# Latent attention: the order of scores, transposes, value products and side products in a step

**Profiler page.** How to read it: one execution, slowest core, us unless ns; L and a number is a source line. 1 busy time by engine, 2 the same in 40 slices (tenths; PEclk the granted TensorE clock), 3 DMA queues, 4 the chain that set the end, 5 groups by cost and what they waited for, 6 DMA issues and landing times. The chain is left out here.

```text
span 2307.8 us, 37934 instructions
## 1 busy us (share of the span) xinstructions
PE 2063.7 (89%) x11974; PEld 977.9 (42%) x11974; DVE 1614.0 (70%) x2431; ACT 1349.7 (58%) x2907; POOL 1079.1 (47%) x1225
## 2 busy tenths in 40 slices
PE   5848898898669999999999999999999999995597
PEld 2534585476423333333334333333333433432254
DVE  6887665956557777767777776777776777773644
ACT  5425773675117677666776776776766776673111
POOL 0727542833055555545555555555554555553000
PEclk8978899989769999999999999999999999997698
DMA  1001301030145766766766766667666676672000
GB/s 33 1 13 50 72 3 32 1 73 13 52 163 219 255 253 227 261 243 223 259 233 249 260 228 248 225 244 266 227 249 227 238 269 229 245 265 84 35 1 19
DMA packets 195082, 374.26 MB, mean 162 GB/s; under 512 B 11888, under 2 KB 156912, under 8 KB 193840
## 3 DMA queue, kind: packets, MB, share of 16 engines
q1 hardware_dynamic: 194864, 371.61, 45.2%
HBM read 182.82 MB, written 171.44 MB: 154 GB/s over the span
## 5 line engine op out<-in xcount | busy, mean ns | idle before, releaser
L1584 DVE TENSOR_REDUCE g.lowest<-g_score 128x1 f32<-128x1024 f32 x514 | 625.0, 1221 | 217.2 <-PE g_score L1553 214.6
L1598 ACT ACTIVATE g.probs<-g_score,g.lowest 128x1024 f32<-128x1024 f32 x514 | 573.0, 1115 | 117.5 <-DVE g.lowest L1584 117.4
L1553 PE MATMUL g_score<-g.keys,g.queries 64*128 64x512 f32 x2056 | 579.5, 641 | 19.7 <-PEq L1473 10.8
L1684 DVE STREAM_TRANSPOSE g.blocks<-g.probs 128x640 f32<-128x640 f32 x513 | 430.6, 840 | 143.3 <-ACT g.probs L1598 122.8
L1578 ACT ACTIVATE g.near<-g_turned 128x384 f32<-128x384 f32 x512 | 249.7, 488 | 251.0 <-PE g_turned L1574 251.0
L1614 PE MATMUL g_mix_ps<-g.far,mid.y_tok 128*64 128x512 f32 x1320 | 326.0, 607 | 0.0
L1574 PEld LDWEIGHTS g_turned<-top.ident,g.probs 128*128 128x128 f32 x1536 | 159.3, 141 | 391.5 <-issue 198.9
L1574 PE MATMUL g_turned<-top.ident,g.probs 128*128 128x128 f32 x1536 | 281.5, 292 | 0.0
L1553 PEld LDWEIGHTS g_score<-g.keys,g.queries 64*128 64x128 f32 x2056 | 161.9, 186 | 224.5 <-issue 147.9
L1704 POOL TENSOR_TENSOR mid.y_tok<-mid.y_tok,g.waves 128x512 f32<-128x512 f32 x128 | 162.0, 1265 | 192.1 <-ACT mid.y_tok L1569 192.1
L1460 POOL TENSOR_TENSOR g.queries<-mid.y_tok 64x256 f32<-64x256 f32 x256 | 185.2, 724 | 19.6
(11 more groups left out here) (364 smaller groups left out, 2893.9 us busy)
## 6 DMA issues: line engine op xcount, KB each, us to landing
g.far<-bounce SPq DMA_DIRECT2D x257, 640.0 KB, 5.8
bounce<-g.blocks SPq DMA_DIRECT2D x256, 640.0 KB, 6.1
g.far<-g.near SPq DMA_DIRECT2D x7, 640.0 KB, 5.7
lt0.v_late<-la0.v SPq DMA_DIRECT2D x6, 512.0 KB, 10.2
lt1.v_late<-la1.v SPq DMA_DIRECT2D x6, 512.0 KB, 10.2
bounce<-g.near SPq DMA_DIRECT2D x4, 640.0 KB, 6.8
top.upto<-g.mixers SPq DMA_DIRECT2D x33, 64.0 KB, 5.6
lt.turns<-turns SPq DMA_DIRECT2D x1, 2048.0 KB, 8.1
```

The costliest lines, as they stand in the source:

```text
L1553: nc.tensor.matmul(score[:, 2 * pair + odd], queries[rows, turn, head, cols], keys[rows, turn, head, pair * CH:(pair + 1) * CH], start=Tru ...
L1584: nc.vector.tensor_reduce(lowest[:, unit, half, r:r + 1], score[:, 2 * half:2 * half + 2].rearrange("p b n -> p (b n)"), AX.X, ALU.max, ne ...
L1598: nc.scalar.activation(probs[:, r % 2, half * 2 * CH:(half + 1) * 2 * CH], score[:, 2 * half:2 * half + 2].rearrange("p b n -> p (b n)"), ...
L1684: nc.vector.transpose(blocks[:, r, :, REST * half:REST * (half + 1)].rearrange("p j t c -> p t j c"), probs[:, r % 2, at:at + REST * P].re ...
```

**Old kernel.**

| What | Value |
|---|---|
| median of three runs | 2308.57 us |
| the profiled execution | 2309.71 us, span 2307.8 us |
| busy, share of the span | TensorE 89%, VectorE 70%, ScalarE 58%, GpSimd 47% |
| 1300 to 1600 us, busy | TensorE 297.43, VectorE 222.74, ScalarE 206.77, GpSimd 164.84 us |
| granted TensorE clock there | 0.99 of full speed |
| one round (pieces at 1400.92 us to pieces at 1444.36 us) | 43.44 us |
| granted TensorE clock, whole span | 0.943 |

**Reference program.**

```python
h = layernorm(x) * ln_scale + ln_bias
c_q, c_kv = h @ w_down_q.T, h @ w_down_kv.T            # 64 wide each
q, k, v = (c_q @ w_up_q.T), (c_kv @ w_up_k.T), (c_kv @ w_up_v.T)   # split into 16 heads of 64
q, k = rope(q), rope(k)
attn = softmax(q @ k.T / sqrt(64))
out = (attn @ v) @ w_out.T + x
```

**Modification.** A step's order on TensorE becomes: both halves of the scores, all six transposes, two value pairs, and last the side products. The six transposes land in two banks and are copied by one instruction. The second of these banks is also the first bank of `side` (three banks `work` in place of `turned` and `side`). Both kinds of pieces are taken by one copy. VectorE takes the first row maximum of a step before the block transpose of the second half. In the steps with side products (0, 1, 3 and 6) ScalarE copies the tiles between its two exponentials, in the others behind them.

```diff
         score = sp.ps("score", [P, 4, CH])
-        turned = sp.ps("turned", [P, CH])
         mix_ps = sp.ps("mix_ps", [P, CH])
-        side = sp.ps("side", [P, 2, CH])
+        work = sp.ps("work", [P, 3, CH])
+        turned, side = work[:, 0:2], work[:, 1:3]
...
+        def take_pieces(act, half):
+            act.wait_ge(m["parts_ready"], 2 * half + 2)
+            act.wait_ge(m["piece_full"], half + 1)
+            nc.scalar.activation(raw[:], side[:], ACT.Copy).then_inc(m["piece_taken"], 1)
+
+        def turn_tiles(pe, r):
+            for half in range(2):
+                for k in range(TURN):
+                    at = half * 2 * CH + k * P
+                    ins = nc.tensor.transpose(turned[:, half, k * P:(k + 1) * P], probs[:, r % 2, at:at + P], ident[:])
             ins.then_inc(m["turn_done"], 1)
...
-        def copy_tiles(act, w, r, half):
-            nc.scalar.activation(near[:, w, TURN * half:TURN * (half + 1), r * P:(r + 1) * P],
-                                 turned[:, 0:TURN * P].rearrange("p (t n) -> p t n", n=P), ACT.Copy).then_inc(m["near_copied"], 1)
+        def copy_tiles(act, w, r):
+            nc.scalar.activation(near[:, w, :, r * P:(r + 1) * P].rearrange("p (k t) n -> p k t n", k=2),
+                                 turned[:, :, 0:TURN * P].rearrange("p k (t n) -> p k t n", n=P), ACT.Copy)\
+                .then_inc(m["near_copied"], 1)
...
-        MIXED_AT = (range(3, 5), range(5, 7), range(7, 8), range(0, 3))
+        MIXED_AT = (range(2, 4), range(4, 6), range(6, 8), range(0, 2))
...
-                                    pe.wait_ge(m["exp_done"], 2 * G + 1)
-                                    score_pair(pe, 0, on, head, chunk, at)
-                                    pe.wait_ge(m["near_copied"], 2 * G + 1)
-                                    turn_tiles(pe, r, 0)
-                                    pe.wait_ge(m["exp_done"], 2 * G + 2)
-                                    score_pair(pe, 1, on, head, chunk, at)
-                                    pe.wait_ge(m["near_copied"], 2 * G + 2)
-                                    turn_tiles(pe, r, 1)
...
+                                    for half in range(2):
+                                        pe.wait_ge(m["exp_done"], 2 * G + half + 1)
+                                        score_pair(pe, half, on, head, chunk, at)
+                                    pe.wait_ge(m["near_copied"], G + 1)
+                                    if step == 1:
+                                        pe.wait_ge(m["out_taken"], H + 2)
+                                    elif step == 2:
+                                        pe.wait_ge(m["piece_taken"], H + 1)
+                                    elif step == 4:
+                                        pe.wait_ge(m["piece_taken"], H + 2)
+                                    elif step == 7:
+                                        pe.wait_ge(m["out_taken"], H + 3)
+                                    turn_tiles(pe, r)
...
                                     mix(pe, w if r < 3 else 1 - w, MIXED_AT[r])
...
+                                    if step in (0, 1, 3, 6):
+                                        pe.wait_ge(m["near_copied"], G + 2)
+                                    if step == 0:
...
+                                        output(pe, mixer_now[0])
+                                    elif step == 1:
...
                                         pieces(pe, 1 - turn, 2 * j)
...
+                                    elif step == 3:
                                         pieces(pe, 1 - turn, 2 * j + 1)
+                                    elif step == 6:
...
+                                        output(pe, mixer_now[1])
...
-                                    turn_blocks(dve, r, 1, G)
                                     if r == 3:
                                         dve.wait_ge(m["combined"], U + 2)
-                                    for half in range(2):
-                                        row_max(dve, unit, (r + 1) % RT, half, G + 1)
+                                    row_max(dve, unit, (r + 1) % RT, 0, G + 1)
+                                    turn_blocks(dve, r, 1, G)
+                                    row_max(dve, unit, (r + 1) % RT, 1, G + 1)
...
+                                    if r == 3:
+                                        act.wait_ge(m["combined"], U + 2)
+                                    exps(act, unit, (r + 1) % RT, 0, G + 1)
+                                    side_next = step in (0, 1, 3, 6)
+                                    if not side_next:
+                                        exps(act, unit, (r + 1) % RT, 1, G + 1)
+                                    act.wait_ge(m["turn_done"], G + 1)
                                     if r == 0:
                                         act.wait_ge(m["near_read"], U + 1)
...
+                                    copy_tiles(act, w, r)
+                                    if side_next:
+                                        exps(act, unit, (r + 1) % RT, 1, G + 1)
```

More of the change, by code:

```diff
@@ L1562, in pieces @@
                                     slice(at * QH, (at + 1) * QH))
[L1563 to L1574, removed]
+            ins.then_inc(m["piece_full"], 1)
+        def take_pieces(act, half):
[7 more added lines that the diff above has]
+                    ins = nc.tensor.transpose(turned[:, half, k * P:(k + 1) * P], probs[:, r % 2, at:at + P], ident[:])
             ins.then_inc(m["turn_done"], 1)
-        def copy_tiles(act, w, r, half):
-            nc.scalar.activation(near[:, w, TURN * half:TURN * (half + 1), r * P:(r + 1) * P],
-                                 turned[:, 0:TURN * P].rearrange("p (t n) -> p t n", n=P), ACT.Copy).then_inc(m["near_copied"], 1)
+        def copy_tiles(act, w, r):
+            nc.scalar.activation(near[:, w, :, r * P:(r + 1) * P].rearrange("p (k t) n -> p k t n", k=2),
+                                 turned[:, :, 0:TURN * P].rearrange("p k (t n) -> p k t n", n=P), ACT.Copy)\
+                .then_inc(m["near_copied"], 1)
         def row_max(dve, unit, r, half, G):
@@ L1614, in mix @@
                     ins = nc.tensor.matmul(out, values[:, at], moving, start=(k == 0), stop=(k == T // 2 - 1))
+                if k == TURN - 1:
+                    ins.then_inc(m["near_read"], 1)
             if pairs[-1] == T // 2 - 1:
                 ins.then_inc(m["mix_done"], 1)
-            elif pairs[0] == 0:
-                ins.then_inc(m["near_read"], 1)
         def take_mixed(act, count):
@@ L1702, in make_parts @@
             n = 8 * half + 3 * kind
-            pool.wait_ge(m["piece_taken"], 2 * half + 2 + kind)
+            pool.wait_ge(m["piece_taken"], half + 1)
             nc.gpsimd.tensor_tensor(both, both, waves[:, at].rearrange("p s n -> p (s n)"), ALU.mult)\
@@ L1740, in _ @@
                                 if j == 0 and w == 0:
-                                    sync.wait_ge(m["piece_full"], 2 * H + 2)
+                                    sync.wait_ge(m["piece_full"], H + 1)
                                     load_w(sync, turn, g + 2)
@@ L1786, in _ @@
                     score_pair(pe, k, 0, 0, 0, 0)
-                mix(pe, 0, range(0, 3))
+                mix(pe, 0, range(0, 2))
                 pe.sem_inc(m["out_full"], 1)
@@ L1809, in _ @@
-                                    pe.wait_ge(m["near_copied"], 2 * G + 2)
-                                    turn_tiles(pe, r, 1)
[L1811 to L1820, removed]
+                                    step = 4 * w + r
+                                    H = 8 * g + 2 * j
+                                    for half in range(2):
+                                        pe.wait_ge(m["exp_done"], 2 * G + half + 1)
+                                        score_pair(pe, half, on, head, chunk, at)
@@ L1824, in _ @@
                                         pe.wait_ge(m["mixed_ready"], U + 2)
-                                        pe.wait_ge(m["near_copied"], 8 * U + 1)
+                                        pe.wait_ge(m["near_copied"], 4 * U + 1)
                                     mix(pe, w if r < 3 else 1 - w, MIXED_AT[r])
-                                    if w == 0 and r == 1:
+                                    if step in (0, 1, 3, 6):
+                                        pe.wait_ge(m["near_copied"], G + 2)
+                                    if step == 0:
+                                        pe.wait_ge(m["out_taken"], H + 1)
+                                        pe.wait_ge(m["mixed_ready"], U + 1)
+                                        pe.wait_ge(mixer_loaded[0], 16 * (4 * g + j + 1))
+                                        output(pe, mixer_now[0])
+                                    elif step == 1:
                                         pe.wait_ge(w_loaded[1 - turn], 16 * (i + 1 + turn))
-                                        pe.wait_ge(m["out_taken"], U + 2)
```

(20 more changed lines are left out.)

**Effect.** The edit saved 3.4% of the run time.

The kernel takes 2228.25 us, the median of four runs (2225.26 to 2237.27), against 2309.47 us for the kernel before on the same chip. The ratio is 0.9656, with a 95% interval of 0.9625 to 0.9686: 81 us less.

The account below looks back on a forecast made before the run. TensorE was taken to bound the attention loop. Savings of 1.6 to 2.9 us a round, less stalls and bank wait, left net 0.6 to 1.6 over 32 rounds: 20 to 50 us, likeliest 38, giving 2,270 us, range 2,236 to 2,302.

Parts of the forecast that it names:

- That TensorE bounds the loop and only what lies between groups can be saved: Attention loop: TensorE is busy 297 of 300 us; every matmul and transpose stays, so only time between groups can go.
- A second score pair behind the first costs 0.86 us and not 1.06: Scores on TensorE: a second pair directly behind the first costs as little as a further value pair, saving 0.2 us a step.
- Six transposes in a row save "up to" 0.16 us: Transposes on TensorE: six in a row may save up to 0.16 us more a step, by the same start-up cost.
- Side products keep their cost: Side products on TensorE: their cost was claimed unchanged, with no saving counted.
- The longer chain to the second half of the scores stalls TensorE: Steps without side products: 5.0 us before the second pair's rewrite stalls three of four by 0.2 to 0.4, about 1 us a round.
- The copy of the six tiles lies between exponentials and so holds the side products in their shared bank, 0.2 us a round: Copy of all six tiles, estimated at 0.8 us: lying between exponentials, it delays side products, costing 0.2 us more a round.

**Why the prediction was wrong in its size.**

The main cause of the measured gain is the number of times that TensorE changes between products of different shape in the array. Before, a round of eight steps had 42 such changes: five in each step (scores, transposes, scores, transposes, value pairs, and back to scores), and one more for each of two output products that stood between transposes and value pairs. The change leaves 24, three in each step. The round became 2.53 us shorter, and 0.41 us of stalls and 0.27 us of a wait for the shared bank were given back in it: 3.21 us for 18 changes, 0.18 us each. Counted by groups, read from start to start, it is the same sum. Three transposes take 0.48 us and six 0.80, one value pair 1.01 and two 1.87, one score pair 1.06 and two 1.92: a group costs 0.15 us beyond its products if they are transposes or value products, and 0.20 if they are scores or output products. The change removes eight groups of transposes, eight of scores and the separate groups of two output products: 8 x 0.15 + 8 x 0.20 + 2 x 0.20 = 3.2 us. With the scores and transposes put apart again, and everything else of the change kept, 16 changes came back and the kernel took 2305.26 us, against 2228.25 with them together and 2309.47 before.

The weight loads show what a change undoes. Where the shape stays, the next product's weights are loaded while the product before is running, 0.21 us ahead of the scores that follow pieces. Where it changes, the load starts within 0.01 us of the new group's first product, at all 576 changes between 1000 and 2000 us of the kernel after. About 0.10 us of the price lies in front of the new group (the last product of a group holds the engine 0.09 to 0.10 us longer than those inside it) and the rest at its head, beside that load.

Point by point:

- **That TensorE bounds the loop and only what lies between groups can be saved: right.** Its 11,974 records are the same, it was busy for 297.43 of 300 us before, and its clock in the loop was 0.99 of full speed in both. Its busy time fell by 87.6 us.
- **A second score pair behind the first costs 0.86 us and not 1.06: right.** Two pairs in a row take 1.92 us where they do not stall. This is 0.2 us a step, 1.6 us a round.
- **Six transposes in a row save "up to" 0.16 us: the mechanism was right, and nearly all of it came.** They take 0.80 us in place of 0.95 to 0.96, in every step, 1.2 us a round. The forecast treated this term as open, from nothing to 1.3 us, and its likeliest time holds about 0.8 of it, where the price of a change seen beside the scores should have been applied here as well. With the six transposes split by a value pair and the scores left together the kernel took 2287.3 us.
- **Side products keep their cost: wrong, this term was put at nothing.** An output product between transposes and value pairs took 1.09 us, and takes 0.99 between value pairs and scores; the score pair behind it takes 0.1 us less too. Side products and scores have the same shape (64 rows, 128 columns), so between them there is no change to pay. Two output products are worth about 0.4 us a round.
- **The longer chain to the second half of the scores stalls TensorE: right in kind, more than twice too large.** The forecast had 5.0 us from the end of the first pair to the next write of the second, with 0.4 us of handovers, and a loss of 1 us a round. In the trace it is 4.4 us from the start of the first maximum to the next weight load, and about 4.6 with the 0.2 us or so from the end of the first pair to that maximum. Operations of one engine overlap by up to 0.1 us, and the handovers are shorter. The stall is 0.14 us in three steps, of which only 0.04 is a late start and 0.10 the weight load that no longer runs ahead. With both maxima ahead of the block transpose it vanished and the kernel took 2216.98 us: the chain had given back 0.41 us a round.
- **The copy of the six tiles lies between exponentials and so holds the side products in their shared bank, 0.2 us a round: the size was right, 0.27 measured, but by luck.** All of it is in the one output product that follows the first step of a round; the copy lies between the exponentials in three other steps too, and there nothing waits. In the first step the copy must also wait for a value pair that still reads the tiles, which the new grouping of the value pairs puts into that step. ScalarE had been free for 0.29 us, and by that much earlier the copy would have ended before the value pairs did, so nothing would have waited:

```profile
1434.78 0.81 ACT L1578 ACTIVATE g.near<-g_work 128x768 f32<-128x768 f32 x1 [0.29 <-PE g_mix_ps L1615]
```

The terms as measured are 1.6 + 1.2 + 0.4 - 0.41 - 0.27 = 2.5 us a round, against 0.6 to 1.6 in the forecast and 2.53 in the trace. The forecast's likeliest time, 2,270 us, stands for 1.2 us a round, and three terms that failed make up the 1.3 us that it lacks. The stall was put at 1 us and is 0.41. The output products were put at nothing and save 0.4. The transposes were counted at about 0.8 and save 1.2.

The rival explanations do not hold. Two more waits in each step, already met, left the time at 2227.3 us, so the price is not that of a wait in front of a group; of the value pairs, those of the middle steps have no wait in front of them and pay it all the same. The merged copies took 320 instructions from ScalarE, which was busy 60% of the span: with scores and transposes apart and all else of the change kept, the kernel took 2305.26 us, so everything else together is worth 4 us. The Trainium skill, in TensorEngine Tiling (Array Packing), section Key Properties, says: "Changing tiling mode (not just tile) drains the TensorE". By that rule, products on 64 rows, on the whole array and on 64 columns are three modes, while pieces, output products and scores share one; the traces agree, with 0.15 to 0.18 us for a change and none between pieces and scores. That it is a drain inside the array was not seen by itself: the runs show the price, where it falls, and that no weight load runs ahead across a change.

**What to carry to other kernels.**

Where TensorE is gapless, count the changes between products of different shape in the array (half the rows, the whole, half the columns). To read their price, take the start-to-start time of a group and of a group twice as long: what the double falls short of two singles is the price (here 2 x 1.01 - 1.87 = 0.15 us for value pairs). Here it was 0.15 to 0.18 us a change, and 18 of them in a 43 us round were worth 3.2 us a round, 4% of the kernel. A busy share of 99% does not show it; weight loads that start only with their own product do. Group products of one shape, put side products beside the kind whose shape they share, and when the same price appears at one boundary, apply it to all. Grouping lengthens the chain between two writes of a buffer, so put the operations that this chain needs first on the other engines.

**What the runs showed of the hardware that was not expected.**

- Four half-array products of 256 columns (the pieces) directly ahead of a score pair do not cost a change: in the kernel before, a single score pair behind them held TensorE for 0.95 us, and behind value pairs for 1.06.
- A wait on TensorE for a semaphore that is already high enough took no measurable time, even between transposes, whose weights go on being loaded ahead: 2227.3 against 2228.25 us with 512 more such waits. A wait that ended 0.04 us late cost 0.14, as the weight load behind it started late as well.
- Not every change has the same price. With the six transposes split by a value pair, the round grew by 1.78 us, although the stall (0.41) and most of the shared bank's wait (0.22) went at the same time: 16 changes between transposes and value pairs cost 2.4 us, 0.15 us each. With the two score pairs put apart by transposes, the round grew by 2.40 us while the stall of 0.41 went: 16 changes beside the scores cost 2.8 us, 0.18 us each.
